# Graph attention block on eight cores: packed weight loads, eight landing buffers, and head attention in 48 f16 rows with two heads side by side

### What does this kernel compute?

```python
def reference(x, adj, nodemask, ...):   # x (8,1024,128), adj (8,1024,1024) 0/1, one edge in 512
    # 1: gated graph network, 3 rounds
    A = (adj != 0)
    for i in range(3):
        m = h @ weight[i]
        aggr = einsum('bst,bsd->btd', A, m)
        h = gru_cell(aggr, h, w_ih, w_hh, b_ih, b_hh)
    # 2: attention of 8 heads of 16
    q, k, v = (h @ W for W in (Wq, Wk, Wv))           # split into heads
    scores = where(adj > 0, q @ k.T / sqrt(16), -1e9)
    x += (softmax(scores) @ v) @ Wo + bo
    # 3 and 4: graph attention (elu with a node mask, then relu)
    Wh = h @ W
    e = leaky_relu((Wh @ a1)[:, None] + (Wh @ a2)[None, :], 0.2)
    x += act(softmax(where(adj > 0, e, -9e15)) @ Wh)
```

### Which lines change?

- Weights: 18 small loads become two packs and one load; the host lays `x`, the packs and the output out so that they are contiguous per partition. All loads are issued by one queue, in the order `x`, first pack, eight adjacency tiles, late pack, eight transposed tiles.
- The adjacency has eight landing buffers. VectorE makes only the edges on arrival; the "no edge" matrix is made later, in two lots. GpSimd's large fill of `k_rows` is gone, many small fills take its place, and the fill of `vp` stands ahead of the first deviations.
- Heads: queries and keys are cut into two f16 parts and stacked in 48 rows. The two heads of a pair stand in one tile, at partitions 0 and 64. The weights are scaled from a bound on their norm, and the exponential takes the scale back. The first pair's rows come directly from a projection with repeated weights, without a DMA.
- Order: a unit is a pair and half of the queries. Two streams of units run four tiles apart. A row use is now one 512-column matmul and one 512-column maximum, and row products of one head are issued in turn with scores of the other. Masks are 64x64 quadrants. The maxima have two parts. Nodes without edges are served by two extra products (`lone`, `vsum_rows`).
- The end: each unit's contexts are copied when its stream ends, and the projection of the first three pairs is issued in three lots among the last divisions. In the graph attention, four 128-column products that subtract a row become one of 512 columns.
- Fillers (`WARM_...`) have other counts and places.

```diff
 SLOT = 32
-Q_BLOCKS = (0, 0, 1, 0, 2, 1)
-K_BLOCKS = (0, 1, 0, 2, 0, 1)
+PARTS = 3
+Q_BLOCKS = (0, 0, 1)
+K_BLOCKS = (1, 0, 0)
 ROWS = HD * len(Q_BLOCKS)
-PARTS = 3
+TOPS = 2
+GROUP = P // 2
+REST = HD * 2 * (PAIRS - 1)
+TOP_UNIT = 64.0
+LOW_TOP = -float(2 ** 21)
+UNITS = 2 * PAIRS
+ROW_BANKS, SCORE_BANKS = 3, 4
+LAG = T // 2
+UNIT_STEPS = T * PAIRS + LAG
+AHEAD = 6
 SLOPE = 0.2
...
-WARM_START, WARM_QKV, WARM_SCORES, WARM_NORM, WARM_HALF, WARM_MAXIMA = 21, 14, 8, 20, 10, 9
+WARM_START, WARM_TOPS, WARM_SCORES, WARM_NORM, WARM_HALF = 21, 8, 6, 20, 10
+WARM_MAXIMA, WARM_ROWS = (7, 5), 4
...
+        lead_uses = row_uses(0) + [("max", 0)] + row_uses(1)[:AHEAD]
+        step_uses = row_uses(1)[AHEAD:]
+        for unit in range(2, UNITS):
+            rows = row_uses(unit)
+            step_uses += rows[:2] + [("max", unit - 1)] + rows[2:]
+        last_max = len(step_uses)
+        step_uses += [("max", UNITS - 1)] + [("sum", hp) for hp in range(PAIRS - 1)]
+        slot_order = lead_uses + step_uses + [("sum", PAIRS - 1), ("wo",)]
...
         def slot_bank(n):
-            return 2 * (n % 4) if n < 2 * T else 2 * (n % 2)
+            return n % ROW_BANKS
+        def score_at(n):
+            return ROW_BANKS + n % SCORE_BANKS
+        def streams(step):
+            at = [(half, *divmod(step - half * LAG, T)) for half in range(2)]
+            return [(half, hp, kt) for half, hp, kt in at if step >= half * LAG and hp < PAIRS]
+        jobs = [(step, half, hp, kt, a) for step in range(UNIT_STEPS) for a in (0, 1) for half, hp, kt in streams(step)]
+        first_job = [sum(1 for j in jobs if j[0] < step) for step in range(UNIT_STEPS + 1)]
...
+            for dst, src in gru_loads:
+                sp.dma_start(dst, src).then_inc(gru_in, 16)
             for n in range(2 * T):
                 k, t = n % STAGES, n % T
-                if n == STAGES // 2:
-                    sp.wait_ge(gru_in, 16 * len(gru_loads))
+                if n == T:
+                    for dst, src in late_loads:
+                        sp.dma_start(dst, src).then_inc(late_in, 16)
                 if n >= STAGES:
-                    sp.wait_ge(stage_used[k], n // STAGES)
+                    sp.wait_ge(stage_used[k], 1)
                 sp.dma_start(stage[:, k, :], (adj, adj_t)[n // T][t * P:(t + 1) * P, :]).then_inc(stage_in[k], 16)
             sp.dma_start(mask_s[:, :], nodemask).then_inc(S["mask_in"], 16)
...
+            pool.memset(qp[:, 0, 0:HALF], 1.0).then_inc(filled_s, 1)
             pool.memset(minus_half[:], -0.5).then_inc(filled_s, 1)
-            pool.wait_ge(filled_s, 2)
+            pool.memset(vp[:, :, :, :], 0.0).then_inc(filled_s, 1)
+            pool.wait_ge(filled_s, 3)
+            pool.memset(vp[:, :, :, HD:HD + 1], 1.0).then_inc(filled_s, 1)
+            pool.memset(wh[:, :, D:OW], 1.0).then_inc(filled_s, 1)
+            pool.memset(minus_s[:], -1.0).then_inc(filled_s, 1)
             deviations(0, 1)
-            filled = 2
-            for dst, value in ((vp[:, :, :, :], 0.0), (vp[:, :, :, HD:HD + 1], 1.0),
-                               (k_rows[ROWS:ROWS + SLOT, :, :], -1.0), (wh[:, :, D:OW], 1.0)):
-                pool.wait_ge(filled_s, filled)
-                pool.memset(dst, value).then_inc(filled_s, 1)
-                filled += 1
+            pool.wait_ge(filled_s, 6)
+            pool.memset(ones_s[:], 1.0).then_inc(filled_s, 1)
+            pool.memset(ones_b[:], 1.0).then_inc(filled_s, 1)
+            pool.memset(all_but_one[:], 1.0 - N).then_inc(filled_s, 1)
+            pool.memset(top_units[:], -1.0).then_inc(filled_s, 1)
+            pool.memset(vparts[:], 0.0).then_inc(filled_s, 1)
+            pool.wait_ge(filled_s, 11)
+            pool.memset(top_units[0:1, :], -TOP_UNIT).then_inc(filled_s, 1)
+            pool.memset(vparts[:, 0, :, HD:HD + 1], float(N)).then_inc(filled_s, 1)
+            pool.memset(hsum[:], 0.0).then_inc(filled_s, 1)
+            pool.wait_ge(filled_s, FILLS)
...
-            dve.wait_ge(consts_ready, 2)
+            dve.wait_ge(consts_ready, 1)
             v.tensor_scalar(nbz_s[:], brz_s[:, 1:2], -1.0, None, ALU.mult).then_inc(consts_ready, 1)
...
-                dve.wait_ge(stage_in[k], 16 * (t // STAGES + 1))
-                v.tensor_scalar(edge01[:, t, :], stage[:, k, :], 0.0, None, ALU.not_equal).then_inc(edge_ready, 1)
...
+            def no_edges(*ts):
+                for t in ts:
+                    v.tensor_scalar(noedge[:, t, :], stage[:, t, :], 0.0, NO_EDGE, ALU.is_le, ALU.mult
+                                    ).then_inc(stage_used[t], 1)
+            no_edges(*range(0, 4))
...
+                    no_edges(*range(4, T))
+                    dve.wait_ge(late_in, 16 * len(late_loads))
+                    for keys in range(2):
+                        v.tensor_tensor_reduce(squares[:, keys, :], w_rows[keys], w_rows[keys], 1.0, 0.0, ALU.mult, ALU.add,
+                                               rowsq[:, keys:keys + 1]).then_inc(S["rowsq_ready"], 1)
+                    v.tensor_scalar(minus_lows[:], ident_s[:], qmask_s, None, ALU.mult).then_inc(consts_ready, 1)
...
+            for i, (keys, h, bank) in enumerate(FIRST_ROWS):
+                dve.wait_ge(S["first_hi_ready"], i + 1)
+                v.scalar_tensor_tensor(out=(q_rows, k_rows)[keys][:, 0, halves[h]], in0=first_hi[:, i, :], scalar=(qmask_s, kmask_s)[keys],
+                                       in1=psum[:, bank, :], op0=ALU.mult, op1=ALU.add).then_inc(S["rows0_ready"], 1)
...
             for use in slot_order[:-2]:
-                if use[0] == "max":
+                if use == ("max", 0):
+                    cut_maxima(0)
+                    dve.wait_ge(S["product_ready"], 1)
+                    v.reciprocal(shrink[:], product[:]).then_inc(S["shrink_ready"], 1)
+                empty(use)
...
+            def row_product(use):
+                _, unit, hp, t, a, h = use
+                rows = slice(a * GROUP, a * GROUP + ROWS)
+                return mm(psum[:, slot_bank(slot_at[use]), :], q_rows[rows, hp, t * P:(t + 1) * P],
+                          k_rows[rows, hp, halves[h]], start=True, stop=True)
...
+            def mask(n):
+                _, half, hp, kt, a = jobs[n]
+                if n >= SCORE_BANKS:
+                    pe.wait_ge(S["prob_ready"], n - SCORE_BANKS + 1)
+                for r in range(2):
+                    rows, cols = slice(r * GROUP, (r + 1) * GROUP), slice((r ^ half) * GROUP, ((r ^ half) + 1) * GROUP)
+                    edges = (noedge_t[rows, kt, halves[0]], crossed[rows, kt, :])[half]
+                    mm(psum[cols, score_at(n), :], identb_s[rows, rows], edges, start=True, stop=False, skip_group_check=True)
+            def score(n):
+                _, half, hp, kt, a = jobs[n]
+                rows = slice(a * GROUP, a * GROUP + ROWS + TOPS)
+                mm(psum[:, score_at(n), :], k_rows[rows, hp, kt * P:(kt + 1) * P], q_rows[rows, hp, halves[half]],
+                   start=False, stop=True, skip_group_check=True).then_inc(S["score_ready"], 1)
+            def context(step):
+                pe.wait_ge(S["prob_ready"], first_job[step + 1])
+                if step == 0:
+                    pe.wait_ge(S["vsum_in"], 16)
+                ns = range(first_job[step], first_job[step + 1])
+                for n in ns:
+                    _, half, hp, kt, a = jobs[n]
+                    if kt == 0:
+                        if hp:
+                            pe.wait_ge(S["pair_saved"], 2 * hp + half - 1)
+                        j = 2 * half + a
+                        mm(psum[SLOT * j:SLOT * (j + 1), 7, :], vsum_rows[:, 2 * hp + a, :], lone[:, halves[half]],
+                           start=True, stop=False, skip_group_check=True)
+                for n in ns:
+                    _, half, hp, kt, a = jobs[n]
+                    j = 2 * half + a
...
+            for step in range(UNIT_STEPS):
+                for half, hp, kt in streams(step):
+                    if kt == 0 and half and not hp:
+                        pe.wait_ge(S["crossed_in"], 16 * 2)
+                    if kt == 0:
+                        pe.wait_ge(max_in[2 * hp + half], 16 * 2)
+                ns = list(range(first_job[step], first_job[step + 1]))
+                for turn in range(2):
+                    rows = []
+                    while todo and len(rows) < 2:
+                        if todo[0][0] == "sum" and step < T * todo[0][1] + LAG + T + 2:
+                            break
+                        use = todo.pop(0)
+                        if use[0] == "turn":
+                            break
+                        if use[0] == "row":
+                            rows.append(use)
+                        else:
+                            fill(use)
+                            if use[0] == "sum":
+                                break
+                    a = 1 - rows[0][4] if rows else turn
```

(111 more changed lines are left out.)

539 lines of the change are left out of this document (295 added, 244 removed).

### Where does the old version spend its time?

How to read it: one execution, slowest core, us unless ns; L and a number is a source line. 1 busy time by engine, 2 the same in 40 slices (tenths; PEclk the granted TensorE clock), 3 DMA queues, 4 the chain that set the end, 5 groups by cost and what they waited for, 6 DMA issues and landing times.

```text
span 349.4 us, 4277 instructions; the slowest of 8 cores (344.5 to 349.4 us)
## 1 busy us (share of the span) xinstructions
PE 307.8 (88%) x1537; PEld 142.7 (41%) x1537; DVE 221.5 (63%) x450; ACT 153.2 (44%) x286; POOL 52.6 (15%) x31
## 2 busy tenths in 40 slices
PE   7539899996966749999999899999989999998994
PEld 2314334443642113333333233222463576744674
DVE  1897362616665985871884898325066876769762
ACT  0130533525180004556556544577502769327770
POOL 0840899600220000000000000000005000110000
PEclk9668999999696657999999999999989989999999
DMA  6929742000028940000000000000000000000011
GB/s 163 291 81 260 243 121 61 0 2 0 0 65 123 117 57 2 0 0 3 0 2 2 16 2 0 1 17 15 1 2 0 0 3 2 0 0 2 1 33 30
DMA packets 10061, 15.01 MB, mean 43 GB/s; under 512 B 2088, under 2 KB 6184, under 8 KB 10040
## 3 DMA queue, kind: packets, MB, share of 16 engines
q1 hardware_dynamic: 7088, 12.84, 16.1%
q10 hardware_dynamic: 2856, 1.71, 1.8%
q0 software_dynamic: 96, 0.20, 0.2%
HBM read 10.63 MB, written 0.52 MB: 32 GB/s over the span
## 4 chain that ended last, share of the span: by engine, by line
PE 71%; DVE 13%; ACT 6%; issue 5%; DMA 3%; POOL 1%; SPq 0%; DVEq 0%; ACTq 0%
PE banks L1126 10%; PE banks L972 9%; PE banks L959 8%; PE banks L961 7%; PE banks L903 7%; PE banks L843 5%; DVE xn L366 4%; PE banks L1041 3%; PE banks L798 3%; PE banks L832 3%; PE banks L1098 2%; PE banks L1046 2%; DMA xs<-in_x 2%; PE banks L853 2%; PE banks L855 1%
## 5 line engine op out<-in xcount | busy, mean ns | idle before, releaser
L707 ACT ACTIVATE work<-banks 128x512 f32<-128x512 f32 x128 | 68.0, 600 | 76.5 <-PE banks L961 76.5
L457 DVE CUSTOM_DVE_ANT_0 junk<-banks,noedge 128x1024 bf16<-128x1024 f32 x64 | 76.9, 1224 | 19.7 <-PE banks L903 17.3
L903 PE MATMUL banks<-k_rows,q_rows 96*128 96x512 bf16 x128 | 43.2, 436 | 8.8 <-DMA k_rows<-kp 5.7
L959 PE MATMUL banks<-noedge_t,identb_s 128*128 128x512 bf16 x128 | 49.1, 384 | 0.4 <-ACT work L707 0.4
L961 PE MATMUL banks<-q_rows,k_rows 99*128 99x512 bf16 x128 | 48.8, 382 | 0.0
L277 POOL TENSOR_TENSOR rstd<-var,minus_half 128x4 f32<-128x4 f32 x8 | 8.1, 1016 | 231.5 <-DVE var L360 231.5
L1126 PE MATMUL banks<-wh,work 128*128 128x129 f32 x256 | 36.0, 290 | 0.1
L972 PE MATMUL banks<-work,vp 128*32 128x512 f32 x256 | 33.8, 605 | 0.0
L1126 PEld LDWEIGHTS banks<-wh,work 128*128 128x128 f32 x256 | 31.4, 197 | 2.7 <-issue 0.6
L293 POOL TENSOR_SCALAR noedge_t<-stage 128x1024 bf16<-128x1024 int32 x8 | 30.0, 3750 | 15.8 <-DMA stage<-in_adj_t 15.3
L559 DVE SCALAR_TENSOR_TENSOR work<-banks,fcol,work 128x512 f32<-128x512 f32 x32 | 23.3, 747 | 10.0 <-PE banks L1041 10.0
(11 more groups left out here) (147 smaller groups left out, 340.0 us busy)
## 6 DMA issues: line engine op xcount, KB each, us to landing
stage<-in_adj SPq DMA_DIRECT2D x8, 512.0 KB, 6.1
stage<-in_adj_t SPq DMA_DIRECT2D x8, 512.0 KB, 4.3
q_rows<-qp SPq DMA_DIRECT2D x6, 192.0 KB, 6.7
k_rows<-kp SPq DMA_DIRECT2D x6, 192.0 KB, 12.8
xs<-in_x SPq DMA_DIRECT2D x1, 512.0 KB, 6.8
out<-ctxn SPq DMA_DIRECT2D x2, 256.0 KB, 2.4
q_rows<-qp SPq DMA_DIRECT2D x6, 64.0 KB, 2.7
xn<-ctxn SPq DMA_DIRECT2D x12, 32.0 KB, 1.9
```

Of the source, the lines that this page charges most:

```text
L457: v.tensor_tensor_reduce(junk[:, n % 2, :], two_banks(bank), noedge[:, t, :], 1.0, LOWEST, ALU.add, ALU.max, rowmax[:, hp, a * T + t:a * T ...
L707: a.activation(work[:, n % PROBS, :], psum[:, 4 + n % 3, :], ACT.Exp).then_inc(S["prob_ready"], 1)
L903: last = mm(psum[:, bank + h, :], q_rows[0:ROWS, 2 * hp + a, t * P:(t + 1) * P], k_rows[0:ROWS, 2 * hp + a, halves[h]], start=True, stop=True)
L959: mm(psum[:, 4 + n % 3, :], identb_s[:], noedge_t[:, kt, (j % 2) * HALF:(j % 2 + 1) * HALF], start=True, stop=False)
```

### How long did it take before?

| | us |
|---|---|
| kernel, median of 3 runs | 353.72 (352.29 to 356.82) |
| the profiled execution's own time | 351.49 |
| its span on the slowest core | 349.4 |
| TensorE busy (matmul) | 307.8 (88%) |
| VectorE busy | 221.5 (63%) |
| ScalarE busy | 153.2 (44%) |
| GpSimd busy | 52.6 (15%) |
| matmuls of rows, masks, scores, contexts (attention) | 43.2, 49.1, 48.8, 33.8 |
| sum and maximum of a row tile (L457) | 76.9, x64 |
| exponential of 128x512 (L707) | 68.0, x128 |
| normalisation (L366) | 17.3, x32 |
| fill of `k_rows` on GpSimd (L287) | 6.9, x1 |

### What happened to the run time?

Run time went down by 8.0%.

The kernel takes 325.39 us (median of 4 runs, 324.55 to 326.55) against 353.04 us before (352.29 to 356.82): a ratio of 0.920, with a 95% interval of 0.908 to 0.933. The profiled execution's span fell from 349.4 to 323.0 us. It is faster, inside the range of 298 to 330 us, but by 28 us where 42 were forecast.

What follows compares the result with a forecast made beforehand. TensorE set the attention's pace; VectorE was to set it in 28 steps afterwards. Savings of 8 (start), 5 (projections), 7 (first maxima), 20 (interleaved attention) and 2 (graph attention) make 42 us less than 353.7, or 312, range 298 to 330.

Steps and rivals of the forecast that it cites:

- Start: Eight first normalisations, slowed while GpSimd fills `k_rows`: with that fill gone, 8 us less, as the loads then must keep up.
- From the end of the rounds to the first scores: Stretch before the first scores: 5 us less by projected rows that skip cuts and a DMA, 7 less at the first maxima.
- shorter cut: First maxima: 22 of 512 columns take 15 us instead of 21; with this, 7 us less between first row and first scores.
- Attention: the step that failed: Interleaved attention, 117.5 us in two windows: VectorE now sets the pace, 97 us in all, so 20 less.
- TensorE's step: Interleaved attention: row products beside scores and masks four abreast bring TensorE to perhaps 2.3 us a step.
- 2.8 us a step said: Interleaved attention: VectorE's 106 row maxima take 71 us, the cuts 8 more, over about 28 steps, 2.8 us each.
- The last 8 steps: End of the interleaved attention: these go by TensorE and ScalarE's four exponentials (0.53 us each), 18 us.
- Graph attention, forecast 2: Graph attention: one product of 512 columns for four of 128 gives some 2 us.
- The other side: Interleaved attention: without overlap and with masks one after another, 36 steps make 158 us, about 372 in all; slower 0.02.

### Why was the prediction right on the side and too high on the gain?

**The outcome's main cause.** The kernel fell from 353.0 to 325.4 us because the way to the first scores of the head attention became 24.4 us shorter (134.5 to 109.6 us into the span, less 0.5 in the three rounds): 8.8 at the start, 7.2 in front of the first row product, 8.4 from there to the first scores. The rebuilt attention behind it gave 1.0 us of 117.5 on the slowest cores. It gave 7.6 on a core that kept its clock (109.9 us), but the slowest core did not keep it.

**Start, forecast 8, measured 8.8: right, and for its reason.** The prediction said that normalisations on VectorE ran slow because GpSimd filled a large tile at the same time. They went from 10.1 to 3.2 us; with a fill of the same size put back they took 9.3 and the kernel 330.0 instead of 325.4. The rest fits `x`, which lands after 4.45 us instead of 6.82; no run put the loads back. The Trainium skill, "SBUF — State Buffer", section "SBUF: two separate sides", says that GpSimd shares a pair of ports with VectorE where VectorE's instruction uses two ports, and that an instruction that gets the pair keeps it to its end. The traces agree: with the fill put back two normalisations stood for 7.1 us beside its 6.9 us, and the median of the eight was 0.61 us.

**From the end of the rounds to the first scores, forecast 12, measured 15.6.** Rows straight from a projection and half-length maxima did what was said; the traces carry this, and no run undid those two parts. A third part was only touched, as a "shorter cut": six rows of the next unit cover the maxima's way through the DMA. With the maxima sent behind those rows the first scores started 2.8 us later (median of eight cores), and the kernel took 325.6 us, no longer than before: the cores that keep their clock spanned 3.5 us more, the slowest ones 1.0.

**Attention: the step that failed.** The prediction had TensorE at 2.3 us a step (one tile of keys for each of the two streams), VectorE at 2.8 as the limit for 28 steps, 2.25 for the last 8, and so 97 us. It took 116.5. TensorE was the limit, not VectorE.

- *TensorE's step was mis-sized.* It is 2.82 us. The 2.3 is what comes out if four quadrant masks count as one product of 0.22 us and each pair of a row product and a score as one. Side by side they do run: with neighbours taken from the same head a unit of four steps took 14.85 us instead of 12.5. But masks took 0.34 and a pair 0.32 when something of another shape stood ahead. In the line of one head's products the first took 0.32, the next 0.22. Four such changes a step at 0.10 to 0.12 us are 0.44 of the missing 0.5; the rest is a pair that waited for a bank that VectorE frees (0.30 for 0.21). The Trainium skill, "TensorEngine Tiling (Array Packing)", section "Tiling Modes", says that a change of tiling mode drains the engine. The traces agree, and price it here at about 0.1 us. When the masks were left out, 2.7 us of TensorE's work in four steps, these four took 11.5 us instead of 12.5.
- *Small products and waits were left out.* With TensorE as the limit they add to it. In four steps they are 0.32 us for nodes without edges, 0.15 for turning maxima, and 0.8 of waits, most of them for VectorE while it cuts maxima; the maxima's way through the DMA (1.67 us) costs 0.13. That makes 12.5 us, 3.13 a step. Two sums of a finished pair add 1.05 us each. On a core at full clock the 28 steps took 88.6 us (108.7 to 197.3) where 79 were forecast. With ten row products done ahead instead of six four steps took 12.07 us.
- *VectorE was sized nearly right* (2.8 us a step said, 11.5 us a unit measured once masks were left out, 2.9 a step). It was the next limit and not the first; it caps what a shorter TensorE step can bring at 1 us a unit.
- *The last 8 steps* took 19.8 us at full clock, and the last contexts 1.5 behind them, where 18 were forecast. Four steps of two streams took 2.74 to 3.80 us: two scores of one head stand in line (0.53 us). Four of one stream took 1.86.
- *The clock was left out, and it sets the slowest core.* In four executions 23 of 32 cores kept TensorE at 2.4 GHz for nearly the whole span (316.0 us, median) and nine did not. Ahead of the first scores TensorE waits for VectorE between row products (busy 4.07 of 5.1 us), and in the traced execution the clock of two cores then fell to 1.2 GHz for some 20 us; the seven low cores of the other executions have nearly the same mean clock (0.953 to 0.958), but no trace. Such cores span 7 us more, and every execution has two or three. On the slowest core the attention took 116.5 us where it took 109.9 at full clock. With two filler products behind each of six row products no core fell to a low mean clock, and the time was 321.8 us although cores at full clock spanned 2.6 us more. In the kernel before every core had a low clock in this place (0.56 to 0.71 over 26.6 us), but VectorE was the busier engine there (21.70 us), and at the first scores the clock was back.

88.6 for 79, 21.3 for 18 and 6.6 for the clock make up the 19.5 us by which 116.5 exceed 97.

**Graph attention, forecast 2, measured none.** One product of 512 columns in place of four of 128 was to be shorter. A step (one tile of keys) took 1.63 us before and 1.62 after. The next lines are from the chain of the changed kernel: mask (L1341), the one product (L1288), sums (L1381).

```profile
264.84 1.09 PE banks L1381 x8
265.93 0.22 PE banks L1341
266.14 0.32 PE banks L1288
```

The product takes 0.32 us and not 0.22; it works on 3 rows of the array and stands behind a mask on 128. Mask and product are 0.54 us; mask and four products took 0.55 before.

**The other side.** It was said that the kernel would reach 372 us if products in different row groups did not overlap. They overlap. When neighbours were taken from the same head, so that row products and scores could not, the cores that kept their clock spanned 13.8 us more. The time rose to 352.25 us, all of the gain, but about half of that rise was a clock that stayed low for longer.

### What carries over to other kernels?

Size a packed step by what a product costs behind one of another shape, not by the column count alone; grouping products of a shape may be worth trying (four changes a step are 0.44 of 2.82 us here; no run grouped them). When one engine is relieved, look up how far behind it the next one stands before the gain is booked. On several cores the time is that of the unluckiest: a stretch in which TensorE waits for another engine just before a dense one slowed nine of 32 by 7 us here, and twelve fillers in it paid for themselves.

### What did the runs show of the hardware that was not expected?

- Products that follow one of another array shape took 0.32 to 0.34 us instead of 0.22 (512 columns, full clock). It held for quadrants behind 48-row products, for 48-row products behind quadrants, and for a 3-row product behind a 128-row one, and not for the mask behind 128-row sums, which works on 128 rows as they do (0.21 to 0.22).
- With the same instructions some cores kept the clock and others lost it, and the busy time in front does not tell them apart: in the same 5.1 us TensorE was busy 4.07 on a core that fell, and 4.07 and 3.76 on cores that did not. With a longer wait for row maxima ahead of the scores 24 of 32 fell instead of nine, with fillers in it none. A fallen clock lasted some 20 us in the changed kernel and some 40 with neighbours of one head, although the trace has TensorE busy all the time.
- One GpSimd fill moved the first gate products by 6.2 us; the shorter landing of `x` (2.4 us) and one load for many small ones can account for no more than the other 2.6.
- A fill held up two of eight normalisations on VectorE for 7.1 us, its own length, and hardly touched the rest: a mean over the eight hides it.
